# Reordering the work between the folded spectrum, the products G and M, and the rounding of h(0) in a fused LSTM and Fourier feed-forward kernel

**Trace summary.** The page is one execution under the profiler, slowest core; times in us unless marked ns, Lnnn a source line. Parts: engine busy times, 40 slices in busy tenths (PEclk is TensorE's granted clock), DMA queues, the critical chain, the costliest instruction groups (busy, mean ns, idle before and its releaser), DMA issues.

```text
span 225.5 us, 2760 instructions; the slowest of 8 cores (223.0 to 225.5 us)
## 1 busy us (share of the span) xinstructions
PE 211.0 (94%) x946; PEld 172.5 (76%) x946; DVE 142.5 (63%) x296; ACT 93.4 (41%) x152; POOL 34.8 (15%) x58
## 2 busy tenths in 40 slices
PE   5859999779999999999999999999999999999990
PEld 3537888768888888888888888888888888888880
DVE  3538785998898865790449625943593367126983
ACT  3639493846852228214632155016501651035051
POOL 4010000000022311313004200400040002001273
PEclk9755999999999999999999999999999999999998
DMA  5999999643201142146302360241025102300023
GB/s 110 215 313 335 326 316 336 179 176 81 89 0 47 46 132 57 47 141 158 124 0 85 114 169 9 90 154 35 0 79 168 36 3 93 96 0 0 0 93 140
DMA packets 20424, 25.89 MB, mean 115 GB/s; under 512 B 1973, under 2 KB 11445, under 8 KB 20154
## 3 DMA queue, kind: packets, MB, share of 16 engines
q1 hardware_dynamic: 20258, 25.58, 37.1%
q10 hardware_dynamic: 152, 0.14, 0.2%
HBM read 18.89 MB, written 6.82 MB: 114 GB/s over the span
## 4 chain that ended last, share of the span: by engine, by line
PE 83%; DMA 4%; DVE 4%; POOL 3%; ACT 1%; SPq 1%; issue 1%; POOLq 1%; DVEq 0%
PE psum L487 79%; DMA x_tile<-x 4%; POOL y_late L1320 1%; PE psum L559 1%; PE psum L454 1%; PE psum L561 1%; DVE u_lo_c L993 1%; SPq L397 1%; PE psum L560 1%; POOL y_rstd L1291 1%; DVE x_bn L934 1%; POOLq L101 1%; ACT u_hi_c L709 0%; POOL x_rstd L1291 0%; DVE rows L1127 0%
## 5 line engine op out<-in xcount | busy, mean ns | idle before, releaser
L1291 POOL TENSOR_TENSOR x_rstd<-x_ve,minus_half 128x1 f32<-128x1 f32 x16 | 13.7, 858 | 54.8 <-DVE x_ve L938 54.8
L1291 POOL TENSOR_TENSOR h_rstd<-h_ve,minus_half 128x1 f32<-128x1 f32 x8 | 4.8, 598 | 105.7 <-DVE h_ve L938 105.7
L984 DVE TENSOR_TENSOR left_lo<-xn,left_hi 128x512 fp32r<-128x512 f32 x6 | 4.1, 690 | 24.0 <-ACT left_hi L727 24.0
L735 ACT CAST left_hi<-gate_c 128x512 fp32r<-128x512 f32 x6 | 3.7, 622 | 32.4 <-DMA gate_c<-blocks_h 32.4
L768 ACT COPY psum<-bias_all 128x512 f32<-128x512 f32 x28 | 16.5, 591 | 0.9
L487 PE MATMUL psum<-w_hi,left_hi 128*128 128x512 f32 x60 | 16.6, 393 | 0.0
L487 PE MATMUL psum<-w_hi,left_lo 128*128 128x512 f32 x60 | 16.4, 391 | 0.0
L487 PE MATMUL psum<-w_lo,left_hi 128*128 128x512 f32 x60 | 16.2, 392 | 0.0
L487 PE MATMUL psum<-u_hi,left_hi 128*128 128x512 f32 x56 | 15.1, 392 | 0.0
L487 PE MATMUL psum<-u_lo,left_hi 128*128 128x512 f32 x56 | 15.1, 392 | 0.0
L487 PE MATMUL psum<-u_hi,left_lo 128*128 128x512 f32 x56 | 15.0, 390 | 0.0
(11 more groups left out here) (173 smaller groups left out, 494.4 us busy)
## 6 DMA issues: line engine op xcount, KB each, us to landing
w_lo_raw<-w SPq DMA_DIRECT2D x2, 1024.0 KB, 15.9
stage<-spectrum SPq DMA_DIRECT2D x2, 1024.0 KB, 18.7
u_lo_raw<-u SPq DMA_DIRECT2D x2, 1024.0 KB, 20.6
x_tile<-x SPq DMA_DIRECT2D x7, 256.0 KB, 4.7
xn<-blocks_x SPq DMA_DIRECT2D x24, 64.0 KB, 2.2
blocks_h<-gate_io SPq DMA_DIRECT2D x6, 256.0 KB, 2.0
gate_c<-blocks_h SPq DMA_DIRECT2D x24, 64.0 KB, 2.0
blocks_x<-xn SPq DMA_DIRECT2D x6, 256.0 KB, 2.0
```

Source lines behind the costliest of these rows:

```text
L735: act.copy(*operand_views(left_hi[0], "h", t)).then_inc(h_hi_ready, 1)
L984: dve.tensor_sub(*lo_views(left_lo[side], left_hi[side], "x", t)).then_inc(x_lo_ready, 1)
L1291: pool.tensor_tensor(r[:, t, :], ve[:, t, :], minus_half[:], ALU.pow).then_inc(ready, 1)
```

**Timings so far.**

| | before |
|---|---|
| median of 3 runs | 226.58 us (226.53 to 251.66) |
| the profiled execution, its own time | 227.26 us |
| its span, slowest core (4) | 225.5 us |
| spans of all cores | 223.0 to 225.5 us |
| TensorE matmul busy (PE) | 211.0 us, 94% |
| VectorE busy (DVE) | 142.5 us, 63% |
| ScalarE busy (ACT) | 93.4 us, 41% |
| GpSimd busy (POOL) | 34.8 us, 15% |

**Computes.**

```python
x = x + layernorm(lstm(layernorm(x), w, u, bias))          # gates i, f, o by sigmoid, candidate c by tanh
x = x + layernorm(ffn(layernorm(x), w_freq, ffn_bias))

def ffn(x, w, bias):                                        # w complex, 512 x 512
    y_freq = einsum('bnd,do->bno', fft(x), w)
    return real(ifft(y_freq)) + bias
```

**Change tried.** Three lists change their order; no instruction is added or taken away.

- ScalarE: the high part of h(0) is made behind the third and fourth rounded chunks of F, and no longer ahead of them.
- VectorE: the low part of h(0) moves behind the folding of the second half of the spectrum and the low parts of F's third and fourth chunks; the four low parts of G come right behind it, ahead of the low parts of u for the gate C and of the statistics of x(2).
- TensorE: three of G's blocks go through all four chunks; the fourth (whose bank h(0) uses) follows, whole.

```diff
--- before.py
+++ after.py
@@ -638,17 +638,15 @@
             pe.wait_ge(x_lo_ready, 2)
             pe.wait_ge(t_hi_ready, 1)
             pe.wait_ge(t_lo_ready, 1)
-            for j in G_ORDER:
-                if M_BANKS[j] == H_BANK:
-                    pe.wait_ge(h_lo_ready, 1)
-                g_chunks(j, (OPENING,))
-            for j in G_ORDER:
-                g_chunks(j, (0,))
-            for pair in (G_ORDER[:2], G_ORDER[2:]):
-                for j in pair:
-                    g_chunks(j, (1,))
-                for j in pair:
-                    g_chunks(j, (KC - 1,)).then_inc(g_done, 1)
+            for chunk in (OPENING, 0):
+                for j in G_ORDER[:-1]:
+                    g_chunks(j, (chunk,))
+            for j in G_ORDER[:-1]:
+                g_chunks(j, (1,))
+            for j in G_ORDER[:-1]:
+                g_chunks(j, (KC - 1,)).then_inc(g_done, 1)
+            pe.wait_ge(h_lo_ready, 1)
+            g_chunks(G_ORDER[-1], (OPENING, 0, 1, KC - 1)).then_inc(g_done, 1)
             for pair in (G_ORDER[:2], G_ORDER[2:]):
                 for d in pair:
                     m_chunks(d, (OPENING, 0))
@@ -870,9 +868,9 @@
             act.copy(t_hi[:], t_hi_raw[:]).then_inc(t_hi_ready, 1)
             act.wait_ge(basis_lo_loaded, 16)
             act.copy(t_lo[:], t_lo_raw[:]).then_inc(t_lo_ready, 1)
-            h_hi(0)
             f_hi_part(2)
             f_hi_part(3)
+            h_hi(0)
             weights_hi(("u", C))
             for j in G_ORDER:
                 g_hi_part(j)
@@ -1194,16 +1192,16 @@
             f_lo_part(0)
             f_lo_part(1)
             row_sums(1)
-            h_lo(0)
             row_differences(1)
             col_fold(2)
             col_fold(3)
             f_lo_part(2)
             f_lo_part(3)
+            h_lo(0)
+            for j in G_ORDER:
+                g_lo_part(j)
             weights_lo(("u", C))
             x_stats(2)
-            for j in G_ORDER:
-                g_lo_part(j)
             x_norm(2)
             turn_blocks("x", 2)
             weights_lo(("u", I))
```

**After the run.** Run time went down by 0.56%.

The kernel after took 225.72 us (median of 6 runs, 225.55 to 225.85), beside 227.23 us for the kernel before in the same comparison: a ratio of 0.9944, 95% interval 0.9927 to 0.9962. On a second occasion it was 225.68 us beside 227.28 us, ratio 0.9925 (0.9895 to 0.9955). So it is about 1.5 us faster; the forecast was no change.

The account below looks back on a forecast made before the run. TensorE, 94% busy, was taken to bound the kernel, the change removing only its pauses: -3 us from the earlier start, +3 us of new waits, +0.1, so 226.6 us, range 225.5 to 227.3.

Parts of the forecast that it names:

- TensorE's earlier start on M: M and the first product of h(0) come about 3 us earlier, offset by 3 us of new waits in F and O.
- The sum: TensorE's time over the reordered stretch: -3 us, +3 us of new waits, +0.1, giving 226.6 us.
- the new pauses between the products of h(0): Pauses of about a us each lower the granted clock for the next products, giving 228.6; over 2% slower had chance 0.02.
- M would start about 3 us earlier: On TensorE, G ends near 43.5 us and M follows at once, where it started at 46.6 before.
- that chain: VectorE's four unfolds of M and u's low parts, waiting with ScalarE: starts 0.6 us later, length stays 11.7 us.
- The terms as written: VectorE after G's low parts near 44.8: u_c 2.36, statistics 1.1, GpSimd wait 0.7, norm and transpose 1.3, u_i 2.3 us.
- the 52.3 of the prediction: Time in us near which VectorE starts the unfolds of M after the change, against 51.71 before.
- a net loss of 0.1 us: TensorE leaves the products of F and O at about the same time: -3 us, +3 us of new waits, +0.1.
- the 0.46 us of slack: Before, TensorE takes the second half of u_o's low parts 0.46 us into the row at 63.42, at 63.9.

**Why the prediction of no change was wrong.**

**The main cause.** The prediction said that TensorE's earlier start on M would be handed back in full, and forecast 226.6 us, no change; measured were 225.72 us against 227.23, ratio 0.9944 (0.9927 to 0.9962). The gain comes from TensorE's pause of 1.8 us ahead of M, which the change takes away, and from the lower clock that follows this pause. In the kernel before TensorE pauses for up to 1.0 us on F's low parts, works 3 us, pauses 1.8 us on G's, and on part of the cores the granted clock then falls to 0.50, 1.2 GHz, for some 3 us of M: M took 8.25 us on three of eight cores and 6.7 on the others. The reordering takes both pauses away, and M takes 6.6 us on all 16 cores profiled. As the slowest of eight cores is timed, a loss that strikes each core by chance is paid more often than on one core.

Two runs show this cause from both sides. With the old order kept and G's fourth block multiplied twice, which fills the pause ahead of M with useless products, the kernel took 225.82 us, ratio 0.9944 (0.9919 to 0.9969): the same gain, with more work, and M at full clock on all eight cores. With the new order kept and a pause of 2.5 us put ahead of M, M took 8.1 to 8.3 us on six of eight cores and the ratio to the kernel before was 1.0002 (0.9979 to 1.0024). There the clock in M explains 0.5 to 0.8 us of some 1.75 (from a ratio of 0.9925 to 1.0002, on different chips); the rest is open.

The timed runs agree, less sharply. In 18 runs of the kernel before, 68 of 144 cores have a mean clock of 0.980 to 0.989, and their spans are 1.57 us above those of the cores at 0.990 or more (224.45 against 222.88); in the kernel after it is one core of 72. The mean can't tell a slow M from a short stretch of lower clock ahead of G: of the three cores with such a mean in the profile before, two had the slow M.

The Trainium skill, "TensorE: Matmul & The Clock Gate", section "HAM oscillation — how this bites in real kernels", describes an array that falls to half its clock while it waits and runs the next burst at that rate. The trace agrees on part of the cores that a burst behind a wait runs at half clock: 0.63, 0.50, 0.50 and 0.67 in four successive us of M. It differs in that the fall came 1.0 to 1.5 us into the burst and not in the wait, and in that the waits were of 1.0 and 1.8 us, where the page's kernel waits 3 to 5.

**The step that failed.** The sum has no term for clock that TensorE gets back: it took the kernel before to be at full clock in M. It was read from the slowest core alone, where M did take 6.7 us; that core was slow for another reason, a lower clock from about 8 to 22 us. The prediction did weigh the clock, but on the wrong side: it feared that the new pauses between the products of h(0) would lower it and give 228.6 us, a figure with no sum behind it. The waits in the kernel after (1.1 us, then 0.7 and 0.4) did not on any of the 16 cores profiled: from 25 to 60 us all show 1.00.

**What held: the gain in order is given back.** Predicted was that M would start about 3 us earlier; it does, 6.7 us behind G's first product and not 9.9. Predicted was that VectorE, which makes u's low parts between the unfolds of M, would start that chain 0.6 us later, for it now idles ahead of G's low parts and for GpSimd: it starts 0.67 us later (15.69 against 15.02 us behind G's first product), with idle times of 1.99, 0.48 and 0.73 us. The terms as written add to 52.6 us and not to the 52.3 of the prediction; neighbouring instructions overlap a little in the rows, and the 7.55 us measured from u_c's start to the first unfold fit 52.3. Predicted was a net loss of 0.1 us at the product with x(2); it is 0.4 us (28.04 against 27.66). TensorE did have the 0.46 us of slack that the prediction read (u_o's low parts ended at 63.42 us, and their second half was taken up at 63.88). But the product that waits starts 0.05 us behind the end of the low part, and the two products behind the wait take 0.58 us and not 0.46. At full clock the change is thus a small loss. The timed runs show the same: cores at a mean clock of 0.990 or more have spans of 223.22 us after and 222.88 before.

**Which part does what.** With G's low parts alone put back behind u_c (the columns of u for gate C) and the statistics of x(2), the rest of the change kept, the kernel took 223.61 us: 2.1 us below the kernel after (225.68 on the same chip) and 1.7% below the kernel before. With G's low parts alone moved ahead in the kernel before, it took 227.45 us, ratio 1.0019: the product with x(2) came 2.0 us later than at full clock before, and M kept the full clock, which is worth 1.5 us where it was lost. So the earlier fold is worth about 2 us at full clock, and the place of G's low parts throws it away. The Trainium skill, "PSUM — Partial Sum Buffer", section "Engine vs sequencer instructions", calls VectorE's queue strictly first in, first out; the trace agrees: u_c's operands were ready at 39.2 us, and VectorE stood idle from 38.1 to 40.1 and took u_c up at 43.1, behind G.

**What stays open.** How much of the 1.5 us is lost in M itself. In the profiled pair the slowest core before (core 4, 225.5 us) and after (core 3, 224.0 us) both had M at full clock; the 1.5 us between them come from ahead of G, whose first product starts at 36.69 us on the one and 34.94 on the other, and the order takes 0.4 us of that back. Full clock in M on cores 0, 1 and 2 would not have shortened that execution. Stretches of lower clock ahead of 22 us stand in profiles of both kernels, on five of eight cores before and on five of 16 after, but those of the kernel after end by 19 us, and of the kernel before four reach 19 to 22. With the pause put back three of eight reach 20 to 22; with the block twice no core has one, though three of its timed runs, at 226.8 to 227.3 us, look as if one had. Nothing that the change touches runs there, and no run here tells chance from another cause. Nor do the sums close: the loss of order (+0.35 us) and the clock (-1.57) make -1.2 us, while the median of the slowest core's span fell by 1.55 (225.55 to 224.0).

**What to carry to other kernels.**

Ask of each pause of TensorE not only how long it is but what clock the work behind it gets, and look at all cores: the slowest core of a single profile need not be slow for the usual reason. When a wait is taken away by moving work ahead in an in-order list, add up the idle time that this opens in that list; work whose operands are already there belongs into such a gap, here 2.4 us of u_c into 2 us of waiting for G. And where a pause can't be removed it can be filled: with products whose results nobody uses in a pause of 1.8 us, this kernel was 1.5 us faster.

**What the runs showed of the hardware that was not expected.**

- A pause of TensorE of 1.8 us, with one of 0.5 to 1.0 us some 3 us ahead of it, was followed by the lower clock on three of eight cores, and not on three others whose pauses were 1.0 and 1.8 us as well. The fall came while M was running, 1.0 to 1.5 us behind the end of the pause by the rows of 1 us, and lasted about 3 us.
- A single pause ahead of M of up to 1.2 us (G's low parts put back) brought no lower clock on any of eight cores; one of 2.5 us brought it on six of eight, with the fall within 0.5 us of its end, ahead of it on some cores and behind it on others.
- With only 0.2 us left of the pause of 1.8 us, and the one on F's low parts still there, no core of eight had the lower clock.
